# A two-layer gated MLP on one core: the first layer's down matrix read once, with one scale for each pair of its units

## The edit

The squares of the down matrix are no longer taken in the gate stage. In the up stage each unit is loaded once; ScalarE takes the squares of two units, TensorE sums them over the partitions, VectorE makes a scale for that pair, and the same two loaded units are split with it. There are four such scales in place of one, and each block's down product is read out with the scale of its pair. The pairs come every 26 tiles, the splits of a pair 8 tiles apart; before, the eight splits came every 4 tiles from tile 23. The chunk buffer takes chunks only. The packed units have three load places in place of two: one for the down units, two for the others. The up stage's search steps fall on two tiles of three, before on three of four; its masks move from tiles 45, 49, 97, 101 to 49, 52, 107, 111. The sum of squares of a chunk moves from e = 7 to e = 6 in the gate stage (e counts pairs of tiles) and from tile 11 to tile 12 in the up stage.

```diff
+NPAIR = NU // 2
+S_WD, S_G, S_U, S_D, N_SCALES = 16, 20, 21, 22, 23
...
-UP_FREE = [k for k in range(4, 128) if k % 4 != 3]
-UP_STEPS = (UP_FREE[:NBITS], [k for k in UP_FREE if k >= 56][:NBITS])
-UP_MASKS = ((45, 49), (97, 101))
-UP_DOWN = tuple(range(23, 23 + 4 * NU, 4))
+UP_FREE = [k for k in range(3, 128) if k % 3 != 2]
+UP_STEPS = (UP_FREE[:NBITS], [k for k in UP_FREE if k >= 60][:NBITS])
+UP_MASKS = ((49, 52), (107, 111))
+
+UP_WD_MAGS = {26 * p + 6 + i: 2 * p + i for p in range(NPAIR) for i in range(2)}
+UP_WD_TOTAL = {26 * p + 9: p for p in range(NPAIR)}
+UP_WD_SCALE = {26 * p + 10: p for p in range(NPAIR)}
+UP_WD_SPLIT = {26 * p + 11 + 8 * i: 2 * p + i for p in range(NPAIR) for i in range(2)}
...
+def unit_slot(n):
+
+    return (0, n // 4 + 1) if n % 4 == 0 else (1 + (n - n // 4 - 1) % 2, (n - n // 4 - 1) // 2 + 1)
+
+
+def unit_after(n):
+
+    if n % 4 == 0:
+        return n + 4
+    i = n - n // 4 + 1
+    return i + i // 3 + 1
...
-def s0_chunk(j):
-    return j if j < 3 else 2 * j - 2 if j < 11 else 8 + j
-
-
-def s0_mag(m):
-    return 3 + 2 * m
...
         def unit_zs(n, k, cols):
-            at = zs_at[n % 2] + k * (JB * UW if n % 2 == 0 else BW)
+            slot, _ = unit_slot(n)
+            at = 3 * JB * UW + (slot - 1) * (KB // 2 + 2) * BW + k * BW if slot else k * JB * UW
             return A[:, at:at + cols]
 
         def unit_q(n, cols):
-            return A[:, q_at[n % 2]:q_at[n % 2] + cols].bitcast(INT32)
+            slot, _ = unit_slot(n)
+            at = 3 * JB * UW + (slot - 1) * (KB // 2 + 2) * BW + 2 * BW if slot else 2 * JB * UW
+            return A[:, at:at + cols].bitcast(INT32)
...
-            def s0(position, src, n):
-                sp.dma_start(raw(0, n), src).then_inc(s0_full, 16)
-
             def chunk_in(j):
                 if j:
                     sp.wait_ge(split_lo, halved(j - 1))
-                if 3 <= j <= 10:
-                    sp.wait_ge(mag_read, j - 2)
-                s0(s0_chunk(j), wg_a[j] if j < NCH else wu_a[j - NCH], KB * CW)
-
-            def mag_in(m):
-                sp.wait_ge(split_lo, halved(m + 2))
-                s0(s0_mag(m), wd_a[m], IB * UW)
+                sp.dma_start(raw(0, KB * CW), wg_a[j] if j < NCH else wu_a[j - NCH]).then_inc(s0_full, 16)
...
             def unit_in(n):
                 kind, c = unit_kind(n)
                 q, z, s, rep, _, cols, _ = UNITS[kind]
-                if n >= 2:
-                    sp.wait_ge(w_ready, n - 1)
-                sp.dma_start(unit_q(n, q.shape[-1]), q[c]).then_inc(unit_full[n % 2], 16)
+                full = unit_full[unit_slot(n)[0]]
+                sp.dma_start(unit_q(n, q.shape[-1]), q[c]).then_inc(full, 16)
                 for k, a in ((0, z), (1, s)):
                     sp.dma_start(unit_zs(n, k, a.shape[-1]),
-                                 a[c].unsqueeze(1).to_broadcast([P // rep, rep, a.shape[-1]]))\
-                        .then_inc(unit_full[n % 2], 16)
+                                 a[c].unsqueeze(1).to_broadcast([P // rep, rep, a.shape[-1]])).then_inc(full, 16)
...
-            unit_in(0)
-            unit_in(1)
+            for n in range(3):
+                unit_in(n)
             for c in range(1, NCH):
                 for e in range(8):
                     if (c, e) in UNIT_AT:
                         n = UNIT_AT[c, e]
-                        if n + 2 < N_UNITS:
-                            unit_in(n + 2)
+                        if unit_after(n) < N_UNITS:
+                            sp.wait_ge(w_ready, n + 1)
+                            unit_in(unit_after(n))
                         if n:
                             unit_out(n - 1)
                     if e == 3:
-                        mag_in(c - 1)
-                    if e == 5:
                         chunk_in(c + 2)
...
-                if k == 2:
-                    mag_in(NU - 1)
-                if k == 3:
-                    chunk_in(NCH + 2)
-                if k % 4 == 2 and 4 < k < 24:
+                if k % 4 == 2 and k < 24:
                     chunk_in(NCH + k // 4 + 2)
-                if k == 13:
+                if k == 14:
                     for row in range(2):
                         sp.wait_ge(kept, row + 1)
                         s_row(2 + row, row)
                 if k + 2 < 4 * NCH:
                     s_stage_in(k + 2)
-                if 6 <= k < 6 + NU:
-                    wd_out(k - 6)
-                    if k - 4 < NU:
-                        wd_in(k - 4)
+                for at, u in UP_WD_SPLIT.items():
+                    if at // BT + 1 == k:
+                        wd_out(u)
+                        if u + 2 < NU:
+                            wd_in(u + 2)
                 if k == 25:
 
                     sp.wait_ge(stored[0], 16 * 29)
                     sp.wait_ge(stored[1], 16 * 29)
+                    sp.wait_ge(wd_stored, 16 * NU)
                     for t in range(BT):
                         row_in(t)
                 if k == 28:
-                    sp.wait_ge(wd_stored, 16 * NU)
                     weights_in(0)
...
             def down_magnitude(m):
-                act.wait_ge(s0_full, 16 * (s0_mag(m) + 1))
-                junk_free(mag_read, m + 1)
-                nc.scalar.activation(act_junk[:, 0:IB * UW], raw(0, IB * UW), ACT.Square, accum_out=mxd[:, m:m + 1])\
-                    .then_inc(mag_read, 1)
+                act.wait_ge(wd_full[m % 2], 16 * (m // 2 + 1))
+                junk_free(wd_mag, m + 1)
+                nc.scalar.activation(act_junk[:, 0:IB * UW], raw(1 + m % 2, IB * UW), ACT.Square,
+                                     accum_out=mxd[:, m:m + 1]).then_inc(wd_mag, 1)
...
             def wd_high(u):
-                if u == 0:
-                    act.wait_ge(wd_scaled, 1)
-                act.wait_ge(wd_full[u % 2], 16 * (u // 2 + 1))
+                m = S_WD + u // 2
+                act.wait_ge(wd_scaled, u // 2 + 1)
                 act.wait_ge(wd_stored, 16 * u) if u else act.wait_ge(u_stored[0], 16 * (N_UNITS // 2))
                 nc.scalar.activation(halves(0, IB * UW)[:, 0:IB * UW], raw(1 + u % 2, IB * UW), ACT.Copy,
-                                     scale=mul[:, S_WD:S_WD + 1]).then_inc(wd_hi, 1)
+                                     scale=mul[:, m:m + 1]).then_inc(wd_hi, 1)
...
-                    if e == 5:
-                        down_magnitude(c - 1)
-                    if e == 7:
+                    if e == 6:
                         chunk_magnitude(c + 2)
 
 
@@ -659,13 +654,13 @@
                         count(pair, UP_STEPS[pair].index(k), act_junk[:, 0:I])
                     if k == UP_MASKS[pair][0]:
                         count(pair, NBITS, act_junk[:, 0:I])
-                if k in UP_DOWN:
-                    wd_high(UP_DOWN.index(k))
+                if k in UP_WD_MAGS:
+                    down_magnitude(UP_WD_MAGS[k])
+                if k in UP_WD_SPLIT:
+                    wd_high(UP_WD_SPLIT[k])
                 if c < 6 and t == 5:
                     chunk_high(NCH + c + 1)
-                if c == 0 and t == 11:
-                    down_magnitude(NU - 1)
-                if (c == 0 and t == 15) or (0 < c < 6 and t == 11):
+                if c < 6 and t == 12:
                     chunk_magnitude(NCH + c + 2)
                 if (c, t) == (5, 15):
...
-            def wd_scales():
-                dve.wait_ge(wd_summed, 1)
-                then(nc.vector.tensor_reduce(out=mx[:, S_WD:S_WD + 1], in_=wd_total, op=ALU.add, axis=AX.X))
-                scale_of_squares(mx[:, S_WD:S_WD + 1], S_WD, 1.0).then_inc(wd_scaled, 1)
-                dve.wait_ge(wd_scaled, 1)
+            def wd_scales(p):
+                dve.wait_ge(wd_summed, p + 1)
+                then(nc.vector.tensor_reduce(out=mx[:, S_WD + p:S_WD + p + 1], in_=wd_total, op=ALU.add, axis=AX.X))
+                scale_of_squares(mx[:, S_WD + p:S_WD + p + 1], S_WD + p, 1.0).then_inc(wd_scaled, 1)
+                dve.wait_ge(wd_scaled, p + 1)
...
-                dve.wait_ge(unit_full[n % 2], 48 * (n // 2 + 1))
+                slot, times = unit_slot(n)
+                dve.wait_ge(unit_full[slot], 48 * times)
...
-                then(nc.vector.reciprocal(inv_a[:, t:t + 1], a))
-                then(nc.vector.tensor_scalar(inv_a[:, t:t + 1], inv_a[:, t:t + 1], 1.0 / H_TOP, un[:, S_WD:S_WD + 1],
-                                             ALU.mult, ALU.mult))
+                then(nc.vector.reciprocal(a, a))
+                then(nc.vector.tensor_scalar(inv_a[:, t, :], un[:, S_WD:S_WD + NPAIR], a, 1.0 / H_TOP, ALU.mult,
+                                             ALU.mult))
...
-                if k in UP_DOWN:
-                    wd_low(UP_DOWN.index(k))
+                if k in UP_WD_SCALE:
+                    wd_scales(UP_WD_SCALE[k])
+                if k in UP_WD_SPLIT:
+                    wd_low(UP_WD_SPLIT[k])
                 if c < 6 and t == 3:
```

(45 more changed lines are left out.)

## The program it belongs to

```python
def _L0_attn_ref(x, w_gate, w_up, w_down):
    s = silu(einsum('bsh,ih->bsi', x, w_gate))
    k = int(0.5 * I)
    _, idx = jax.lax.top_k(-jnp.abs(s), k)
    ...
    flat = flat.at[rows, idx.reshape(B * S, k)].set(0.0)
    s = flat.reshape(B, S, I)
    s = s * einsum('bsh,ih->bsi', x, w_up)
    return einsum('bsi,hi->bsh', s, w_down)

def _L0_ffn_ref(x, gate_Wq, up_Wq, down_Wq, ...):
    Wg, Wu, Wd = dequantize(gate_Wq, ...), dequantize(up_Wq, ...), dequantize(down_Wq, ...)
    h = silu(einsum('bsh,ih->bsi', x, Wg)) * einsum('bsh,ih->bsi', x, Wu)
    return einsum('bsi,hi->bsh', h, Wd)

x = x + _layernorm(_L0_attn_ref(_layernorm(x), ...))
x = x + _layernorm(_L0_ffn_ref(_layernorm(x), ...))
```

## Where the time went without the edit

| What | Value |
|---|---|
| time, median of 3 | 3110.1 us (3108.47 to 3110.4) |
| profiled execution | 3104.54 us, span 3102.7 us |
| TensorE busy | 2861.2 us, 92% |
| VectorE busy | 2055.3 us, 66% |
| ScalarE busy | 1263.3 us, 41% |
| GpSimd busy | 221.2 us, 7% |
| chain that ended last | 71% TensorE, 12% VectorE, 10% DMA |
| HBM read, written | 358.65 MB, 108.00 MB |

### Profiler output for the unedited kernel

How to read it: one execution, slowest core, us unless ns; L and a number is a source line. 1 busy time by engine, 2 the same in 40 slices (tenths; PEclk the granted TensorE clock), 3 DMA queues, 4 the chain that set the end, 5 groups by cost and what they waited for, 6 DMA issues and landing times.

```text
span 3102.7 us, 45299 instructions
## 1 busy us (share of the span) xinstructions
PE 2861.2 (92%) x19842; PEld 1971.4 (64%) x19842; DVE 2055.3 (66%) x2748; ACT 1263.3 (41%) x1289; POOL 221.2 (7%) x201
## 2 busy tenths in 40 slices
PE   7977787995589899999999999999999999999998
PEld 5654455663356578744589854489854489864477
DVE  7655666695699847679878769887868886041101
ACT  3332333474447436254635353643533652011100
POOL 1000000021122330000000000000000000000000
PEclk9988899997799999999999999999999999999999
DMA  5566666754353453423234433325243323322222
GB/s 196 177 196 201 205 227 238 262 180 161 135 212 119 137 206 144 169 95 145 102 156 150 158 116 145 129 100 197 88 171 142 119 104 149 119 90 101 109 112 92
DMA packets 84262, 469.58 MB, mean 151 GB/s; under 512 B 7008, under 2 KB 29792, under 8 KB 57184
## 3 DMA queue, kind: packets, MB, share of 16 engines
q1 hardware_dynamic: 67168, 404.80, 36.4%
q0 software_dynamic: 16896, 61.87, 5.1%
HBM read 358.65 MB, written 108.00 MB: 150 GB/s over the span
## 4 chain that ended last, share of the span: by engine, by line
PE 71%; DVE 12%; DMA 10%; ACT 3%; issue 2%; POOL 1%; SPq 0%; ACTq 0%; DVEq 0%; POOLq 0%
PE psum L1174 69%; DVE search_rows L937 4%; DMA rows<-in_wd_a 3%; DMA rows<-in_wg_a 2%; DMA wda_dram<-rows 2%; PE psum L1164 2%; DVE candidates L947 1%; POOL y_rows L528 1%; ACT y_rows L608 1%; DVE weights L822 1%; DMA rows<-in_wu_a 1%; DVE rows L890 1%; DMA search_rows<-in_sd 1%; ACT rows L594 1%; DVE junk L937 1%
## 5 line engine op out<-in xcount | busy, mean ns | idle before, releaser
L1174 PE MATMUL psum<-weights,transposed 128*128 128x256 f16 (+2 forms) x14592 | 1870.2, 291 | 131.4 <-ACT y_rows L602 123.8
L1174 PEld LDWEIGHTS psum<-weights,transposed 128*128 128x128 f16 (+1 forms) x14592 | 1441.3, 99 | 549.5 <-issue 74.3
L1174 PE MATMUL psum<-transposed,weights 128*128 128x512 f16 (+1 forms) x4608 | 921.2, 363 | 23.3 <-DVE transposed L799 13.6
L1174 PEld LDWEIGHTS psum<-transposed,weights 128*128 128x128 f16 x4608 | 453.5, 99 | 488.8 <-issue 24.6
L608 ACT ACTIVATE junk<-search_rows,candidates 128x2752 uint8<-128x2752 f32 x192 | 495.9, 2583 | 242.3 <-DVE candidates L947 205.0
L937 DVE TENSOR_SCALAR_CACHE_REDUCE junk<-search_rows,candidates 128x2752 uint8<-128x2752 f32 x186 | 572.3, 3077 | 4.4
L1088 DVE SCALAR_TENSOR_TENSOR y_rows<-psum,hb_scales,y_rows 128x512 f32<-128x512 f32 x88 | 66.0, 750 | 315.0 <-PE psum L1174 314.9
L602 ACT ACTIVATE y_rows<-psum,unscales 128x344 f32<-128x344 f32 x256 | 134.9, 540 | 277.9 <-PE psum L1174 268.4
L608 ACT ACTIVATE y_rows<-search_rows,candidates 128x2752 uint8<-128x2752 f32 x64 | 165.5, 2585 | 67.3 <-DVE candidates L947 60.8
L937 DVE TENSOR_SCALAR_CACHE_REDUCE search_rows<-search_rows,candidates 128x2752 uint8<-128x2752 f32 x62 | 190.8, 3078 | 1.9
L707 ACT ACTIVATE y_rows<-psum,unscales 128x512 f32<-128x512 f32 x88 | 59.6, 677 | 303.1 <-PE psum L1174 303.1
(11 more groups left out here) (115 smaller groups left out, 1495.5 us busy)
## 6 DMA issues: line engine op xcount, KB each, us to landing
weights<-wgu_dram SPq DMA_DIRECT2D x44, 2048.0 KB, 7.9
weights<-wda_dram SPq DMA_DIRECT2D x16, 2816.0 KB, 10.6
weights<-wdb_dram SPq DMA_DIRECT2D x16, 2816.0 KB, 9.5
rows<-in_wd_a SPq DMA_DIRECT2D x16, 1408.0 KB, 12.7
s_dram<-y_rows POOLq DMA_DIRECT2D x32, 688.0 KB, 8.6
search_rows<-s_dram SPq DMA_DIRECT2D x16, 1376.0 KB, 7.9
weights<-s_dram SPq DMA_DIRECT2D x32, 688.0 KB, 4.7
su_dram<-y_rows POOLq DMA_DIRECT2D x32, 688.0 KB, 7.8
```

What stands on the lines that cost most here:

```text
L1174: last = nc.tensor.matmul(PS[:, 4 + bank, at:at + width], lhs(hx, hw, kb, m), rhs(hx, hw, kb, m), start=n == 0, stop=n == 3 * blocks - 1)
```

## Measured

Run time went down by 5.2%.

The changed kernel takes 2946.8 us (median of 4; 2942.75 to 2948.63) against 3109.28 us before, a ratio of 0.9481 (95% interval 0.9469 to 0.9492): 162 us faster. 2980 us was predicted, within a range of 2942 to 3042 us. The profiled execution has a span of 2943.9 us.

What follows compares the result with a forecast made beforehand. The prediction took TensorE's matmuls, at 148.3 ns undisturbed, as the floor, with about 200 us lost to waits and clock; 60 to 65 us (gate) plus 65 to 70 (up) made 130: 3110 - 130 = 2980 us, range 2942 to 3042.

Steps and rivals of the forecast that it cites:

- The loss that can be had back: Gate and up stages, 150 to 1050 us: about 92 + 108 = 200 us lost as TensorE idle time and lowered granted clock.
- The down matrix's first read, through the buffer of the chunks, makes the gate stage's loss: Gate stage: the down matrix's 25.12 us load and squares delay the next chunk's load; removal gives 60 to 65 of 92 us.
- A chunk load issued at about e = 5 (e counts the pairs of tiles of a chunk), its squares at e = 6, for a few us a chunk: Gate stage, after the change: a load over 12 us stalls TensorE; a few us expected for each chunk.
- A split every 4 tiles loses 117 us in eight, and spread they hide: Up stage: one split took 28.8 us where 4 tiles need 14.2; spread over 13 tiles each, 65 to 70 us back.
- The masks, now late, may hold up the end by 5 to 10 us: End of the up stage: the later masks may delay it by 5 to 10 us.
- the squares of the first layer's down matrix in the up stage: Up stage: the new squares, 8 on ScalarE, were called small, together with four scales.
- Chunk loads stay at 31.79 us and ScalarE stands before each: Strongest way to slower: 13 chunks cost 20 us each, 260 us against 200 lost now, about 3170 us; slower had chance 0.05.

## Review

### Why the prediction was right in direction and range, and too small in the gate stage

The kernel got 162 us faster; 130 were forecast, 2980 us against 2946.8 measured. The prediction counted the loss in the gate stage (the gate matrix's chunks, 150 to 595 us) and in the up stage (the up matrix's chunks, 595 to 1146 us). The loss that can be had back was sized rightly: 92 us in the gate stage and 108 in the up stage, by the matmuls' undisturbed 148.3 ns. Of it 87 and 76 us came back, by the matmuls that fall into the two stages of each trace.

**The main cause.** Two waits for DMA made most of the loss; the change removes one and shortens the other. In the up stage, each split of a unit of the first layer's down matrix waited for the store of the split before it, 91.8 us of idle ScalarE in all, the engine that empties TensorE's banks. With the splits alone spread from every 4 tiles to every 10, the kernel took 3045.4 us, 64 us less than the 3109.3 before. In the gate stage, the next chunk landed 34 to 42 us after its buffer was free: the down matrix's read came first, and one of the two loads stood behind the 2.1 MB of a packed unit of the second layer's down matrix (a packed down unit) and took 25 to 32 us, while ScalarE and TensorE stood before the squares. In the changed kernel it lands 7 to 22 us after, and TensorE's wait for chunk squares in that stage falls from 50.7 to 12.4 us. Removing the read of the down matrix in that stage alone gave 22 us (3087.3 us). Issuing the chunk's load as soon as its buffer was free gave 51 us more (3036.4 us): the fourth and fifth chunk then landed 7 us after the buffer was free in place of 37 and 41, ahead of the packed down unit and not behind it.

**The down matrix's first read, through the buffer of the chunks, makes the gate stage's loss: wrong as put.** The chain of the kernel before showed the down matrix's load at about 25 us, and the prediction read that as its price. Four of its eight loads took that long, the others 6 to 10 us. Without the read the gate stage ended at 573.9 us in place of 594.9, 21 of 88 us: the wait for the down matrix became a wait of 54 us for the chunk, whose five loads took 15 to 31 us. The read mattered mostly because it held the buffer: the chunk's load cannot start before it has ended.

**A chunk load issued at about e = 5 (e counts the pairs of tiles of a chunk), its squares at e = 6, for a few us a chunk: the step that failed.** The prediction took e = 5 from the kernel before. The changed kernel issues this load at e = 3, where the down matrix's load had stood, ahead of the packed unit that is loaded at e = 5 and of the waits that go with it. With the read gone and the load still at e = 5, it went out 8.5 to 11.4 us after its buffer was free, and TensorE waited 71.7 us for chunk squares in the gate stage; at the early place it went out within 0.04 us, and TensorE waited 28.6 us. That was the term mis-sized: 60 to 65 us were forecast for the gate stage and 88 came. With the down matrix's read gone and only the load's issue moved, the stage ended at 526.4 us, 68 us earlier than before. The last 20 us are shared by the third load place, 17 us in the stage (506.8 against 523.6 us with two places, 12 us in the time), and what is left, about 3 us, by the move of the squares and whatever else differs.

That the time fell within the range owes something to luck. What the prediction had reckoned with, no first read and the load still at e = 5, gave 21 us in the stage and not 60 to 65 (measured with two load places and the squares at e = 7); the early issue and the third load place, which it had at nothing, made up for that and more.

**The third load place was not in the sum, and could not be added to it.** (The packed units have one place for the down units and two for the others, before two for all.) Alone, on the kernel before, it gave 52 us (3057.6 us), because it moves the packed down units' loads away from the chunks', whose slowest then lands in 8.7 us in place of 31.8. In the changed kernel it is worth 12 us, as the early issue has already removed most of the same wait. The four parts measured alone on the kernel before (no first read, third load place, splits spread, search steps moved) give 22 + 52 + 64 + 11 = 149 us, and the whole 162; the sum is near only because one cure overlapped while another, the early issue, is in none of the four.

**A split every 4 tiles loses 117 us in eight, and spread they hide: right, but for the size of the loss.** The up stage got 72 us shorter, where 65 to 70 were forecast. Spreading alone, from every 4 tiles to every 10, shortened it by 61 us, moving the search steps alone by 11. The matmuls put the whole loss of the stage at 107 us, so 117 was too much for the splits.

**The masks, now late, may hold up the end by 5 to 10 us: not seen.** TensorE runs 114.87 us without a gap up to the first transposes of the changed kernel, 768 matmuls (149.6 ns each):

```profile
871.24 114.87 PE psum L1170 x768
986.11 1.91 PE psum L1160 x16
```

Instead, 10 us went to something that the sum had called small, the squares of the first layer's down matrix in the up stage: TensorE waited for them twice, 7.4 and 2.8 us.

**Chunk loads stay at 31.79 us and ScalarE stands before each: this way to slower did not come.** To the end of the up stage TensorE waits three times for chunk squares, 18.4 us. Chunk loads of 27 us did occur with two load places, and even then TensorE waited only 31.0 us. They were issued as soon as their buffer was free.

Not tried: the changed kernel with the chunk's load put back to e = 5 and three load places. So how far the third place alone would carry the gate stage without the early issue, once the down matrix's read is gone, stays open.

### What to carry to other kernels

When a wait ends with a DMA, look at when it was issued and what stood ahead of it on the queue before pricing the work it belongs to. Here a transfer that TensorE in the end waited for was best issued the moment its buffer was free, ahead of bulk loads with slack. And two parts of a change that cure the same wait don't add: here one was worth 52 us alone and 12 us beside the other.

### What the runs showed of the hardware

**A load's time depends on what was issued ahead of it.** In the traces of all eight kernels, the load of a gate chunk's 1.4 MB took 15.0 to 31.8 us when it was issued up to 21 us behind a packed down unit's 2.1 MB, and 5.7 to 8.7 us when no such unit had been issued in the 32 us before, even where one was issued 6 us behind it (7.0 and 6.8 us). All these loads go by one queue, q1. The Trainium skill, "DMA: Bandwidth & Descriptors", section "Queues, rings and completion order", says that on each DMA engine a ring's descriptors are consumed in ring order. These traces agree: without the first read of the down matrix, the load of one chunk took 31.3 us issued 4 us behind the packed down unit, and 6.8 us once it was issued 6 us ahead of it.

**A VectorE instruction of one element in each partition took 3 us while GpSimd multiplied.** The update of the search candidates is usually 0.21 us; in the kernel before a pair of them lasted until a GpSimd multiply had ended (VectorE, then GpSimd, then VectorE):

```profile
703.11 0.15 DVE L941 TENSOR_SCALAR flips<-counts 128x1 int32<-128x1 f32 x1
703.18 3.08 POOL L528 TENSOR_TENSOR y_rows<-y_rows,weights 128x1376 f32<-128x1376 f32 x1 [14.99 <-ACT y_rows L602]
703.23 0.15 DVE L943 TENSOR_SCALAR flips<-counts 128x1 int32<-128x1 f32 x1
703.30 3.11 DVE L947 SCALAR_TENSOR_TENSOR candidates<-candidates,flips,next_bits 128x1 int32<-128x1 int32 x2
```

The TENSOR_SCALAR between, with one tensor as input, took its usual 0.15 us. The 496 candidate updates cost 132.7 us in the kernel before and 102.5 us in the changed one, so fewer of them met a multiply. The Trainium skill, "SBUF — State Buffer", section "SBUF: two separate sides", says that VectorE and GpSimd share a port pair as an exclusive lock, which a VectorE operation with two SBUF inputs needs against a GpSimd operation that reads SBUF; the trace agrees, 3.11 us for a pair beside the multiply against about 0.35 us without.
